# A mixture-of-experts layer: the next expert's token counts are read at the end of the current expert's gate and up phase

## The diff under test

The load of the ten counts and the shape moves become a function, `read_widths(e)`. For the next expert it is now called between the last gate and up block of the current one and the wait for `s_mul`. For expert 0 it is called in `shared_m2(1)`, before the wait for `s_mul` there. The moves are unchanged: three instructions, of four, four and two shapes. In `shared_m2` the wait for `s_idx` comes ahead of that for `s_mul`.

```diff
+                shapes = [E.shape_register(i) for i in range(20)]
+                count = [E.alloc_register(f"count{i}") for i in range(10)]
+                one = E.alloc_register("one")
+                E.reg_mov(one, 1)
+
+                def shapes_of(e):
+                    return shapes[10 * (e % 2):10 * (e % 2) + 10]
+
+                def read_widths(e):
+
+                    if e >= NE:
+                        return
+                    E.load(count, nreg[0:1, e * 10:(e + 1) * 10])
+                    for a in range(0, 10, 4):
+                        E.move_shape(shapes_of(e)[a:a + 4], [[(one, n), (one, one), (one, one), (one, one)]
+                                                             for n in count[a:a + 4]])
+
                 def shared_m2(ihalf):
-                    E.wait_ge(s_mul, 11 * (ihalf + 1))
                     if ihalf == 0:
                         E.wait_ge(s_idx, 1)
+                    else:
+                        read_widths(0)
+                    E.wait_ge(s_mul, 11 * (ihalf + 1))
...
-                shapes = [E.shape_register(i) for i in range(20)]
-                count = [E.alloc_register(f"count{i}") for i in range(10)]
-                one = E.alloc_register("one")
-                E.reg_mov(one, 1)
                 for e in range(NE):
-                    mine = shapes[10 * (e % 2):10 * (e % 2) + 10]
-                    E.load(count, nreg[0:1, e * 10:(e + 1) * 10])
-                    for a, b in ((0, 4), (4, 8), (8, 10)):
-                        E.move_shape(mine[a:b], [[(one, count[i]), (one, one), (one, one), (one, one)]
-                                                 for i in range(a, b)])
+                    mine = shapes_of(e)
                     for b in range(2):
                         E.wait_ge(s_trev[b], 8 * (e + 1))
                     for k in range(11):
                         m1(m1_no(e, k), mine[0:2])
+                    read_widths(e + 1)
                     E.wait_ge(s_mul, m1_no(e, 11))
```

## What the kernel has to compute

```python
def _swiglu(x, w13_, w2_):
    gu = x @ w13_.T                       # gate and up, H = 2048 to 2 x 1408
    g, u = jnp.split(gu, 2, axis=-1)
    return jax.nn.silu(g) * u @ w2_.T     # down, 1408 to 2048
scores = jax.nn.softmax(x @ gate_w.T, axis=-1)
topk_w, topk_ids = lax.top_k(scores, TOP_K)
...
def body(acc, ew):
    w13_e, w2_e, c_e = ew
    y = _swiglu(x, w13_e, w2_e)
    return (acc + c_e[:, None] * y, None)
out, _ = lax.scan(body, jnp.zeros_like(x), (w13, w2, combine.T))
out = out + _swiglu(x, sw13, sw2)
```

## Where the time went without the edit

| | before |
|---|---|
| time, median of 3 (lowest to highest) | 2951.21 us (2949.5 to 2951.62) |
| profiled execution: time, span of its slowest core | 2945.87 us, 2944.1 us |
| spans of the 8 cores | 2908.9 to 2944.1 us |
| TensorE matmul (PE), weight load (PEld) busy | 2450.8 us (83%), 1693.8 us (58%) |
| VectorE, ScalarE, GpSimd busy | 1145.6 us (39%), 713.6 us (24%), 568.8 us (19%) |
| granted clock, mean by core | 0.916 to 0.925 |
| HBM read, per core | 814.35 MB, 310 GB/s with the writes |

### One profiled run, no edit

One profiled execution on the slowest core, in us unless ns is written; L12 is line 12 of the kernel. 1 busy time (PEld: TensorE's weight loads), 2 busy tenths in 40 slices (PEclk: granted clock), 3 DMA queues, 4 the chain that ended last, 5 costly groups with the idle time before them and its releaser, 6 DMA issues. The chain is left out here.

```text
span 2944.1 us, 52512 instructions; the slowest of 8 cores (2908.9 to 2944.1 us)
## 1 busy us (share of the span) xinstructions
PE 2450.8 (83%) x22821; PEld 1693.8 (58%) x22869; DVE 1145.6 (39%) x1719; ACT 713.6 (24%) x1040; POOL 568.8 (19%) x633
## 2 busy tenths in 40 slices
PE   4666569969999888888898988889889898888993
PEld 2343334434448576675766757567576676757671
DVE  4777840110132243433424343343432434334244
ACT  2555630000011212212122221222212222121213
POOL 2122004301001131221312112121121312212112
PEclk7888789989999999999999999899999999999996
DMA  9999799959838898999989999899998999989874
GB/s 278 220 235 228 155 201 145 145 92 142 121 76 154 153 193 176 177 186 178 190 165 185 176 179 185 161 197 183 175 189 164 195 176 180 177 169 180 159 152 159
DMA packets 292488, 511.72 MB, mean 174 GB/s; under 512 B 206311, under 2 KB 236391, under 8 KB 251106
## 3 DMA queue, kind: packets, MB, share of 16 engines
q0 software_dynamic: 80144, 376.65, 72.1%
q1 hardware_dynamic: 211106, 131.24, 17.4%
q10 hardware_dynamic: 1008, 0.46, 0.1%
HBM read 814.35 MB, written 98.66 MB: 310 GB/s over the span
## 5 line engine op out<-in xcount | busy, mean ns | idle before, releaser
L557 PE MATMUL pb_big<-xt,wb 128*128 128x0 bf16 (+1 forms) x12672 | 1296.9, 267 | 146.9 <-issue 67.5
L557 PEld LDWEIGHTS pb_big<-xt,wb 128*128 128x128 bf16 x12672 | 1031.5, 100 | 347.5 <-DVE arena L860 48.6
L572 PE MATMUL pb_big<-ws,arena 128*128 128x0 bf16 (+1 forms) x4224 | 567.5, 279 | 58.2 <-DVE arena L860 42.1
L860 DVE TENSOR_TENSOR arena<-sg,pb_big 128x512 bf16<-128x512 f32 x396 | 254.0, 683 | 730.5 <-PE pb_big L557 720.0
L1007 ACT ACTIVATE sg<-pb_big 128x512 f32<-128x512 f32 x396 | 214.9, 595 | 1319.3 <-PE pb_big L557 1037.3
L572 PEld LDWEIGHTS pb_big<-ws,arena 128*128 128x128 bf16 x4224 | 269.1, 98 | 310.8 <-DVE arena L860 45.4
L886 DVE SCALAR_TENSOR_TENSOR stream<-arena,comb,stream 128x2048 f32<-128x2048 bf16 x120 | 282.0, 2350 | 291.4 <-DMA arena<-yrows,cidx 291.3
L572 PE MATMUL pb_small<-ws,arena 128*128 128x0 bf16 (+1 forms) x2112 | 296.4, 284 | 53.3 <-DMA ws<-sw2t 22.0
L572 PEld LDWEIGHTS pb_small<-ws,arena 128*128 128x128 bf16 x2112 | 137.3, 98 | 184.9 <-issue 22.7
L345 POOL DMA_DIRECT2D wb<-w13t x162 | 90.4, 558 | 743.0 <-PE pb_big L557 720.3
L1014 ACT ACTIVATE xt<-pbtB 128x1024 bf16<-128x1024 bf16 x128 | 131.1, 1024 | 390.9 <-PE pbtB L586 300.4
(11 more groups left out here) (122 smaller groups left out, 1155.4 us busy)
## 6 DMA issues: line engine op xcount, KB each, us to landing
wb<-w13t POOLq DMA_DIRECT2D x162, 1024.0 KB
ws<-w2t POOLq DMA_DIRECT2D x64, 1408.0 KB, 12.3
yrows<-arena SPq DMA_DIRECT2D x512, 128.0 KB
wb<-sw13t POOLq DMA_DIRECT2D x22, 1024.0 KB
wb<-xk SPq DMA_DIRECT2D x16, 1024.0 KB, 5.7
wb<-xv SPq DMA_DIRECT2D x16, 1024.0 KB, 8.3
w13bf<-w13t POOLq DMA_DIRECT2D x14, 1024.0 KB, 22.5
wb<-w13bf POOLq DMA_DIRECT2D x14, 1024.0 KB
```

The source lines that it names most:

```text
L557: ins = E.matmul(dst, wbuf[:, part * 2048 + hc * 128: part * 2048 + (hc + 1) * 128], rhs, start=(hc == 0), stop=(hc == 15), skip_group_che ...
L572: ins = E.matmul(dst, ar(H0 + ici * 1024 + t * 128, 128), rhs, start=(ici == 0), stop=(ici == IC - 1), skip_group_check=True)
L860: ins = E.tensor_mul(hcol(k, half), sgs[half][:], pbs[2 + half][:, 0:512])
```

## Timing with the edit

Run time went down by 1.1%.

| | before | after |
|---|---|---|
| time, median of 4 (lowest to highest) | 2951.41 us (2949.5 to 3144.5) | 2917.35 us (2911.74 to 2919.38) |
| ratio, 95% interval | | 0.9894 (0.9877 to 0.9911) |
| span of the profiled execution, slowest core | 2944.1 us | 2917.6 us |
| mean span of the 8 cores | 2931.0 us | 2893.1 us |
| granted clock, mean by core | 0.916 to 0.925 | 0.930 to 0.939 |

By the medians the change takes 34 us off, where 61 were forecast; the interval of the ratio spans 26 to 36 us. Runs in which one die was held at a lower clock are left out of all ratios here, and of the medians of the experiments.

The account below looks back on a forecast made before the run. TensorE was taken as the busiest engine, about 90% busy in both phases. Idle stretch 2.9 plus clock 2.1 make 5.0 us per expert; 3.8 counted after the weight stream, 61 us in all: 2890 us, range 2862 to 2928.

Parts of the forecast that it names:

- Idle stretch: Between two experts TensorE stands still 3.3 us behind ScalarE's last eviction; 0.4 us stays, so 2.9 us go.
- Clock: After the idle stretch, granted clock 0.50 loses some 2.1 us per expert; with idle near 1.1 us it stays up.
- The sum of both terms: At each expert's start, the idle stretch and clock savings together: 5.0 us per expert, 80 us over 16.
- The read fits into the wait for VectorE's product: At gate and up phase end, read and moves of about 3.1 us fit TensorE's 3.40 us idle, adding nothing.
- What the weight stream takes back: Later in the gate and up phase, waits for weight blocks take back part; 3.8 us of the 5.0 are counted.
- The hole in the DMA engines' work: At 1656 to 1658 us DMA is 0.13 busy, first block's buffer not free; worth about 3.5 us, closes with earlier start.
- The other side: At gate and up phase end, read follows the wait; nothing saved, one more microsecond low clock per expert; slower: chance 0.03.

## Review

### Why the prediction was right in its mechanism and too high in its gain

**Main cause.** Reading the counts early takes about 5 us out of the start of every expert: 3.3 us of idle stretch (4.05 to 0.73 us on average) and 1.7 us of low clock in the first weight block (7.28 to 5.55 us). The weight stream then takes half back, because the DMA engines are full throughout the gate and up phase and TensorE waits for later blocks instead: 2.6 us of the lead are left when the down phase starts, 2.6 x 16 = 41 us, less about 0.3 x 16 = 5 us by which the down phases got longer (49.98 to 50.30 us). The mean span of the 8 cores fell by 38 us in the profiled executions, the measured time by 34 (2951.4 to 2917.4). With weight blocks that are half as large to read, the same change kept 4.76 us per expert and took 73.8 us off (2808.2 to 2734.4); with full blocks, and as there the stores of the experts' rows at fixed addresses, it took off 31 us (2976.0 to 2944.8).

**Idle stretch, forecast 2.9 us: right, a little small, at 3.3 us measured.** It was read as the time from ScalarE's last eviction to the next expert's first matmul, less 0.4 that was held to stay; none of the 0.4 stayed. The load of the ten counts made it: with the load early and only the shape moves left there, the moves started 0.15 us after the last eviction in place of 2.6 us, and roughly 70% of the gain was there (ratios to the kernel before, all three with the stores of the experts' rows at fixed addresses: 1.0052 with load and moves late, 0.9970 with the load early, 0.9936 with both early, each within about 0.002).

**Clock, forecast 2.1 us: right, a little large.** The forecast was that behind 4 us of idle the granted clock is at 0.50 (1.2 of 2.4 GHz), and that a stretch near 1 us would keep it up. Behind 0.73 us it stayed at 1.00 at 101 of 120 boundaries, and the first block got 1.7 us shorter on average. At the other 19 it was near 0.50 all the same, as here in the kernel after on core 4 (a line of the timeline: start us, us, engine, line, [idle before]; then a stage: us, busy us of PE, PEld, DVE, ACT, POOL, then clock, DMA share, GB/s):

```profile
1130.16 2.12 PE L557 MATMUL pb_big<-xt,wb 128*128 128x0 bf16 x13 [0.73 <-DVE arena L945]
1131.50:1133.50 2.00, 2.00 (x14) 1.63 (x13) 0.00 (x0) 0.00 (x0) 0.00 (x0) 0.50 0.92 245
```

So the idle stretch alone does not decide it; what else does stays open. The sum of both terms, forecast 5.0, measured 5.05 us at the second block: so close because one term was 0.4 us too small and the other 0.4 us too large, which is luck.

**The read fits into the wait for VectorE's product: right, and with more room than forecast.** It was held to take 3.1 of 3.4 us after the last matmul. In fact it starts while the last matmuls still run: the moves begin 0.75 us after the last matmul ends. The wait between the phases was 3.59 us before and 3.67 after. Where weight blocks of half the bytes shortened that wait to 1.38 us, it was 1.43 with the early read. The Trainium skill, "Perfetto Trace Analysis", Sequencer Loop, says that the sequencer pushes an engine instruction into the engine's queue and starts a control instruction itself. By that it can read registers while matmuls are still queued, and the 0.75 us agree: behind a drained engine the moves came 2.6 us after the wait ended.

**What the weight stream takes back, forecast 1.2 of 5.0 us: the term that was mis-sized.** The mechanism was the right one, but the term was too small: 2.5 us were taken (5.05 us at the second block, 2.59 at the down phase). The hole in the DMA engines' work that an earlier start can close was read at one boundary and came to 3.5 us. Others are smaller, as these stages of the kernel before show, some 10 us after the last down matmul at an earlier boundary (columns as above):

```profile
1278.00:1280.00 2.00, 2.00 (x29) 1.85 (x27) 1.29 (x2) 0.00 (x0) 0.53 (x1) 1.00 0.60 101
1280.00:1282.00 2.00, 2.00 (x29) 1.85 (x27) 0.00 (x0) 1.09 (x2) 0.00 (x0) 1.00 0.71 111
```

Here it is 2 x (0.40 + 0.29) = 1.4 us. The mean over 120 boundaries is 2.0 us: the share is 0.59, 0.52 and 0.89 in the three stages of 2 us from 10 us after the last down matmul, and 0.99, 0.98 and 1.02 in the kernel after. So the forecast's hole was too large for the mean boundary. That the 2.0 us of hole set the 2.6 us that were kept is not shown: the holes are 1.6 to 2.2 us from core to core, the kept leads 0.7 to 5.0. The mean DMA share of the whole phase rose from 0.97 to 1.00, and it is 1.00 to 1.01 on every core after. Yet the cores' engines moved 189 to 200 GB/s in the phase, and those that moved most kept most (200 GB/s and 5.0 us on core 3, 189 GB/s and 0.7 us on core 6). A full share thus does not say how much gets through; this speaks for a limit behind the engines, which the cores share unequally, but no run isolates it. The profile page of the kernel after shows who fills the engines (packets, MB, share of 16 engines):

```profile
q0 software_dynamic: 80144, 376.65, 73.8%
q1 hardware_dynamic: 210530, 130.72, 17.5%
```

The software queue (q0) and the other large queue (q1) add up to 91% of the 16 engines over the span. The weight loads are in q0: with weight blocks half as large to read, its share fell from 71.8% to 57.4% (the counts read late and the stores at fixed addresses in both), and that of q1 did not fall. The Trainium skill, "Trainium Kernel Development and Optimization", Key Constraints, has the DMAs of the SyncE, ScalarE and GpSimd queues run on the same 16 DMA engines; the profile agrees as far as it goes, at 91% for the two together.

**VectorE's product, which the forecast left out.** The waits for it rose from 40.6 to 59.6 us on the slowest core. That is no second limit: VectorE itself was waiting for DMA. In its program the product of a block stands behind the step that adds a tile of the previous expert's result, and that step waits for gathered rows (kernel after, core 7):

```profile
1563.40 2.35 DVE L898 SCALAR_TENSOR_TENSOR stream<-arena,comb,stream 128x2048 f32<-128x2048 bf16 x1 [3.77 <-DMA arena<-yrows,cidx]
1565.67 1.28 DVE L872 TENSOR_TENSOR arena<-sg,pb_big 128x512 bf16<-128x512 f32 x2
1567.00 5.72 PE L557 MATMUL pb_big<-xt,wb 128*128 128x0 bf16 x64 [1.60 <-DVE arena L872]
```

On the slowest core VectorE stood 291.3 us for these rows before and 372.9 after (means of the 8 cores 284 and 350):

```profile
DVE stream L886 <- DMA arena<-yrows,cidx: 291.3, 79, 8.7
DVE stream L898 <- DMA arena<-yrows,cidx: 372.9, 88, 9.7
```

With weight blocks half as large to read it stood there not at all, and no wait for the product was left inside the phase on that core. The wait at the phase's end, into which the read fits, is of the same make: at the end of the phase shown, the step had stood 3.06 us for its rows, and with the lighter blocks the wait shrank from 3.6 to 1.4 us.

**The other side, 2967 us by a read that follows the wait:** did not come, since the wait between the phases stayed.

Open is whether the stream's limit lies in the DMA engines or in the memory behind them, why cores kept so unequal a share of the lead, and why the down phases got 0.3 us longer.

### What to carry to other kernels

Here the register load on TensorE's sequencer cost its full time (2.6 us) where the engine was drained and nothing where matmuls were still queued, so try it just behind the last long batch and ahead of that batch's wait. What a saved idle stretch is worth is bounded by the next resource: if loads wait for buffers that the same engine frees, measure the hole in the DMA share over many iterations and all cores, not one. Here the mean hole (2.0 us) lay closer to the mean gain that was kept (2.6 us) than the sum of idle stretch and clock (5.0 us) did, but core by core the two did not go together. And a wait for an engine is worth following one step further: VectorE's product was late because VectorE waited for DMA.

### What the runs showed of the hardware that was not expected

- Short stretches of idle can cost clock too, and the same stretch does not always: behind 0.73 us the granted clock was near 0.50 at 19 of 120 boundaries and 1.00 at the rest; behind 1.5 to 1.6 us, with only the moves left late, it fell at 35 of 67; behind 3.9 us and more, in the kernel before, at all 120.
- With the DMA engines' share at 1.00 to 1.01 on all eight cores, what they moved still differed from 189 to 200 GB/s, and with it what a core kept of the saved time.
- Ten counts loaded from on-chip memory kept TensorE's sequencer for about 2.5 us (the moves came 2.60 us after the last eviction with the load there and 0.15 us without), some six times the 0.43 us of the three shape moves that use them.
